# A layer norm's statistics, root and place in the order of four fused blocks on eight cores

## The chip, the cores and the metric

The kernel runs on the 8 cores of one Trainium2 chip, each core with 16 of the 128 sequences and no exchange between cores. The metric is the device time of the slowest core in microseconds (us). Three runs of the kernel before gave 356.66, 357.64 and 358.40 us; their median is 357.64 us.

## The reference

The reference applies four blocks in a row to `x` of 128 x 64 x 128 (in each, the layer norm of the running `x` is the input and a gated result is added):

```python
x = x + tanh(g_xattn[0]) * xattn_0(layernorm(x), ctx)      # 16 heads of 8
x = x + tanh(g_ffn[0])   * moe_0(layernorm(x))             # 32 experts of 64, 8 of 32 by groups, one shared
x = x + tanh(g_xattn[1]) * xattn_1(layernorm(x), ctx)      # 16 heads of 64
x = x + tanh(g_ffn[1])   * moe_1(layernorm(x))             # 8 experts of 512, 2 of 8
```

with `layernorm(x) = (x - mean) / sqrt(var + 1e-5)` over the last axis of 128.

## The kernel before

A core holds its tokens as 8 tiles of 128 (`NT`), in 4 pairs for the attentions and 2 groups of four tiles (n = 0, 1) for the experts. It runs four stages, `attention_0`, `experts_0`, `attention_1`, `experts_1`, each a block in which every engine has its own program, written out by hand, and semaphores join them. Within an engine the order of the text is the order of execution; a wait holds all that stands behind it. A stage's end joins all engines. Products are made from a rounded high part and a rest (three matmuls in place of one): ScalarE makes the high part of an activation, VectorE or GpSimd the low part; weights are split in the same way.

**The layer norm** (class `LayerNorm`, L46 to L116). VectorE takes statistics of a tile (`bn_stats`, L61: for even and odd columns a count, a mean and a sum of squares). `variance` (L63 to L77) joins the halves with seven small operations on all tiles of the call (L67, L68, L69, then L71, L72, L73, then L75), with a drain between the three groups. The root is either ScalarE's (`square_root` L79, then `over_root` with VectorE's reciprocal, at the start of the kernel) or VectorE's: `scale` (L107) is an integer guess (L92, L94) and three refinements of three operations each (L100, L102, L104). `normalized` (L112) then makes one operation a tile (L114). `variance` is called eight times: on 2 and 6 tiles at the kernel's start, and on 4 tiles in each later call.

**The first attention's end** (i = 3, the last pair). VectorE runs `softmax_shift(3, 0)` (row maximum L538, subtraction L540), the older denominators (L547, L549), an update of `x` (L556) and its statistics, then `variance` for tiles 0 to 3, then `softmax_shift(3, 1)`, `scale`, `f0.normalize` (z for the experts), the denominators of (3, 0), the low part of z (L155), the denominators of (3, 1), and the routing of the experts (`score_groups` to `over_their_sum`). ScalarE runs the exponential of (3, 1) behind the shift, then `keep_heads` (L640), the high part of the last weight chunk (L645), the high part of z, and the sigmoid (L225). GpSimd waits for the variance, makes the low part of a weight chunk (`weights_low(3)`, L483, three operands in SBUF), and then normalizes the probabilities (L468) as denominators come. TensorE turns z as soon as it is there, then makes the logits, and only then the last pair's products.

**The first experts.** 34 steps g = 17 n + j; in each TensorE makes gate (L874 to L876), the spread of the weights (L903), up, and the down product of step g - 4 (L893 to L895). VectorE makes `raised` (L1055) and `hidden` of the step before (L1037), and behind them one piece of other work a step: for n = 0 the refinement and z of group 1 (j = 0 to 3) and its routing (j = 9 to 14); for n = 1 the update of x (j = 6), `variance`, `guess` and the first refinement (all at j = 7), two more (j = 8, 9), and z for the next attention's queries (j = 9, 13). `spread` of a step waits for the `hidden` of two steps before it. GpSimd makes the low part of `hidden` (L966) in each step, and in some of them splits weights (L951; L959 and L961). TensorE turns group 1's z at n = 0, j = 5; the next attention's z at n = 1, j = 11; its queries' products come at j = 12 to 15.

**The second attention's end** (i = 3, `last`). VectorE computes the router's choice of two (`compare`, `count_before` L189 and L192, `choose_two` L198 to L289), updates x (L1218), and then makes the four low parts of the attended values (`output_low`, L1241), for which `output` (L1460 to L1462, 24 matmuls) waits. ScalarE's `tanh` (L294) stands between its two `output_high`. **The second experts' start**: TensorE turns the weights (L306), then the attended values (L1609); ScalarE first adds the bias to these (L1646) and stores the weights' rows (L313).

## Time and profile before

| | |
|---|---|
| three runs, median | 357.64 us |
| the profiled execution, its own time | 358.29 us |
| its span on the slowest core (core 5) | 356.5 us |
| spans of the eight cores | 351.7 to 356.5 us |
| mean granted clock of TensorE, by core | 0.953 to 0.966 |
| stages on core 5, by their first instruction | 0, 75.5, 167.9, 259.4 us |

The profile is of one execution and of its slowest core, core 5. A share of the clock of 1.00 is 2.4 GHz and 0.50 is 1.2 GHz. The times of a row are microseconds from the span's start; "idle before" names what ended the engine's wait. 1.8 us of the execution's own time lie outside the span.

### The profile page before, as it was taken

How to read it: one execution, taken by the hardware profiler on the slowest of the kernel's cores; microseconds unless marked ns; L12 is line 12 of the kernel's file. 1: busy time of each engine (PE TensorE's matmuls, PEld its weight loads, DVE VectorE, ACT ScalarE, POOL GpSimd, SP SyncE). 2: the span in 40 equal slices, each digit the busy share in tenths (PEclk: the TensorE clock that was granted, in tenths of full speed). 3: DMA queues.
4: the chain of work that ended last, by engine and by line, in shares of the span. 5: the costliest groups of instructions: out<-in, count | busy, mean ns of one | idle time of the engine just before them, and what ended most of it. 6: DMA issues, size and time to landing. Idle time of an engine off the chain costs nothing. (4 is left out here: it accounts for less than half of the span.)

```text
span 356.5 us, 7535 instructions; the slowest of 8 cores (351.7 to 356.5 us)
## 1 busy us (share of the span) xinstructions
PE 314.2 (88%) x2874; PEld 255.3 (72%) x2874; DVE 266.2 (75%) x555; ACT 214.3 (60%) x367; POOL 145.0 (41%) x127
## 2 busy tenths in 40 slices
PE   1769884799999997999989999989699999999994
PEld 0558663677876775786877988778668788888883
DVE  2766898868678558844698939899468898777876
ACT  2668873635764543554384673745487778778770
POOL 2278784404975997443445765644000000000000
PEclk9999997599999999899999999999699999999999
DMA  4850322000000200000411221200025000710000
GB/s 93 212 157 10 128 75 74 0 3 0 2 1 1 59 3 0 0 3 0 125 56 22 99 63 61 63 4 0 2 33 207 0 2 3 206 32 29 0 1 31
DMA packets 7572, 16.55 MB, mean 46 GB/s; under 512 B 2016, under 2 KB 2656, under 8 KB 7536
## 3 DMA queue, kind: packets, MB, share of 16 engines
q1 hardware_dynamic: 5952, 11.80, 11.7%
q0 software_dynamic: 1152, 4.19, 3.8%
q8 instruction: 23, 0.38, 0.5%
q10 hardware_dynamic: 432, 0.07, 0.1%
q14 instruction: 13, 0.11, 0.1%
HBM read 15.50 MB, written 0.56 MB: 45 GB/s over the span
## 5 line engine op out<-in xcount | busy, mean ns | idle before, releaser
L966 POOL TENSOR_TENSOR e_hidden_lo<-e_hidden,e_hidden_hi 128x512 fp32r<-128x512 f32 x32 | 41.9, 1309 | 36.4 <-ACT e_hidden_hi L990 36.3
L1684 DVE TENSOR_TENSOR e_hidden_lo<-e_active,e_hidden_hi 128x512 fp32r<-128x512 f32 x64 | 43.6, 690 | 12.9 <-ACT e_hidden_hi L1644 10.7
L1653 ACT ACTIVATE e_active<-work,b_sb 128x512 f32<-128x512 f32 x48 | 32.7, 686 | 13.7 <-PE work L1799 11.9
L1055 DVE TENSOR_TENSOR e_raised<-e_up,e_gated 128x512 f32<-128x512 f32 (+1 forms) x34 | 23.4, 690 | 21.5 <-PE e_up L876 16.0
L1000 ACT ACTIVATE e_gated<-e_gate 128x512 f32<-128x512 f32 (+1 forms) x34 | 20.2, 594 | 21.8 <-PE e_gate L876 21.7
L990 ACT ACTIVATE e_hidden_hi<-e_hidden 128x512 fp32r<-128x512 f32 x34 | 21.2, 627 | 19.1 <-DVE e_hidden L1037 19.0
L1644 ACT ACTIVATE e_hidden_hi<-e_active 128x512 fp32r<-128x512 f32 x48 | 29.9, 622 | 0.0
L1343 ACT ACTIVATE a_probs<-a_probs 128x1024 f32<-128x1024 f32 x8 | 8.5, 1060 | 22.5 <-DVE a_probs L1229 22.5
L1037 DVE TENSOR_TENSOR e_hidden<-e_spread,e_raised 128x512 f32<-128x512 f32 x32 | 21.8, 680 | 0.0
L468 POOL TENSOR_TENSOR a_probs<-a_probs,a_rden 128x1024 f32<-128x1024 f32 x8 | 15.2, 1900 | 13.3 <-DVE a_rden L549 13.2
L1797 PE MATMUL work<-zT_hi,w_hi 128*128 128x512 f32 x48 | 19.6, 408 | 0.1
L1798 PE MATMUL work<-zT_lo,w_hi 128*128 128x512 f32 x48 | 18.9, 393 | 0.0
L1799 PE MATMUL work<-zT_hi,w_lo 128*128 128x512 f32 x48 | 18.7, 391 | 0.0
L1196 POOL TENSOR_TENSOR w_lo<-a_staging,w_hi 128x1024 fp32r<-128x1024 f32 x6 | 14.3, 2387 | 8.9 <-issue 8.9
L733 PE MATMUL a_scores<-a_ks,a_qm 32*128 32x64 f32 x256 | 12.2, 345 | 5.2 <-DVE a_probs L540 3.1
L733 PEld LDWEIGHTS a_scores<-a_ks,a_qm 32*128 32x128 f32 x256 | 11.0, 251 | 8.0 <-issue 4.5
L1177 POOL TENSOR_TENSOR a_probs<-a_probs,a_rden 128x512 f32<-128x512 f32 x14 | 14.2, 1038 | 5.8 <-DVE a_rden L1236 5.8
L903 PE MATMUL e_spread<-weightsT,pick 128*128 128x512 f32 x32 | 13.3, 415 | 2.8 <-DVE e_hidden L1037 2.8
L538 DVE TENSOR_REDUCE a_top<-a_scores 128x16 f32<-128x1024 f32 x8 | 9.7, 1213 | 6.7 <-PE a_scores L733 6.5
L874 PE MATMUL e_gate<-zT_hi,w_hi 128*128 128x512 f32 (+1 forms) x34 | 14.3, 421 | 0.3 <-PEq L378 0.3
L893 PE MATMUL late<-e_hidden_hi,w_hi 128*128 128x512 f32 (+1 forms) x34 | 14.2, 417 | 0.2 <-DVE e_hidden_lo L1096 0.2
L745 PE MATMUL a_turned<-ident_sb,a_probs 128*128 128x128 f32 x64 | 11.2, 331 | 2.8 <-POOL a_probs L468 2.8
(278 smaller groups left out, 1003.2 us busy)
## 6 DMA issues: line engine op xcount, KB each, us to landing
a_staging<-in_w_moe POOLq DMA_DIRECT2D x8, 512.0 KB, 4.0
e_spread<-f_rows SPq DMA_DIRECT2D x16, 256.0 KB, 6.3
fa_q<-in_w_attn SPq DMA_DIRECT2D x4, 512.0 KB, 6.2
kept_staging<-in_w_moe SPq DMA_DIRECT2D x3, 640.0 KB, 4.9
a_staging<-in_w_moe SPq DMA_DIRECT2D x2, 640.0 KB, 4.8
out<-x_sb SPq DMA_DIRECT2D x2, 256.0 KB, 2.0
x_sb<-in_x SPq DMA_DIRECT2D x1, 384.0 KB, 6.6
ctxT_sb<-in_ctxT SPq DMA_DIRECT2D x1, 384.0 KB, 7.4
```

Of the source, the lines that this page charges most:

```text
L733: last = pe.matmul(scores[:, g, t, half, b, :], q, ks[rows, i % 2, 2 * t + b, :], start=True, stop=True)
L966: pool.tensor_tensor(hidden_lo[:, g % RING, :], hidden[:, g % RING, :], hidden_hi[:, g % RING, :].bitcast(F32), ALU.subtract).then_inc(hid ...
L990: act.activation(hidden_hi[:, g % RING, :], hidden[:, g % RING, :], ACT.Copy, bias=0.0).then_inc(hidden_hi_ready, 1)
L1000: act.activation(gated[0:m, g % 2, :], gate[0:m, g % 2, :], ACT.Silu, bias=0.0).then_inc(gated_ready, 1)
L1037: dve.tensor_tensor(hidden[:, g % RING, :], spread[:, j % 2, :], raised[:, g % 2, :], ALU.mult).then_inc(hidden_ready, 1)
L1055: dve.tensor_tensor(raised[0:m, g % 2, :], up[0:m, g % 2, :], gated[0:m, g % 2, :], ALU.mult).then_inc(raised_ready, 1)
L1644: act.activation(hidden_hi[:, g % RING, :], active[:, g % 4, :], ACT.Copy, bias=0.0).then_inc(hi_ready, 1)
L1653: act.activation(active[:, q % 4, :], up_bank(q), ACT.Gelu, bias=s.b1[:, q:q + 1]).then_inc(active_ready, 1)
L1684: dve.tensor_tensor(lo, active[:, g % 4, :], hi.bitcast(F32), ALU.subtract).then_inc(lo_ready, 1)
L1797: pe.matmul(up_bank(q), w_hi, z_hi, start=True, stop=False)
L1798: pe.matmul(up_bank(q), w_hi, z_lo, start=False, stop=False)
L1799: pe.matmul(up_bank(q), w_lo, z_hi, start=False, stop=True).then_inc(s.up_mm, 1)
```

## The change

It changes five places. `variance` aggregates each tile's statistics with one `bn_aggr` and adds epsilon in one operation over all tiles of the call; the mean is then read from the pair that `bn_aggr` writes. At the first attention's end the last maximum and subtraction stand ahead of the variance, the denominators of (3, 0) directly behind it, and the root is ScalarE's with one refinement by VectorE in place of the guess and three. In the first experts the chain for n = 1 is dealt out over j = 7 (variance), 8 (guess), 9 to 11 (refinements) and z at 11; the turn of z and the queries' products come one step later, the second turn stands behind one of the last down products, and GpSimd's weight splits stand one or two steps earlier. At the second attention's end the low parts stand ahead of `choose_two`, the third early up product behind the weighted values, and `tanh` behind both `output_high`. The second experts turn the attended values first.

```diff
     def variance(self, dve, k, n):
-        r = slice(k, k + n)
-        mean_even, mean_odd = self.stats[:, r, 1], self.stats[:, r, 4]
-        dve.drain()
-        dve.tensor_tensor(self.mean[:, r], mean_even, mean_odd, ALU.add)
-        dve.tensor_tensor(self.rstd[:, r], mean_even, mean_odd, ALU.subtract)
-        dve.tensor_tensor(self.var[:, r], self.stats[:, r, 2], self.stats[:, r, 5], ALU.add)
-        dve.drain()
...
+        dve.drain()
+        for t in range(k, k + n):
+            dve.bn_aggr(self.moments[:, t, :], self.stats[:, t, :])
+        dve.drain()
+        dve.tensor_scalar(self.var[:, k:k + n], self.moments[:, k:k + n, 1], 1.0, EPS, ALU.mult, ALU.add).then_inc(self.variance_ready, 1)
         dve.drain()
...
+                softmax_shift(i, 1)
                 if i == N - 1:
                     s.ln.variance(dve, 0, 4)
-                softmax_shift(i, 1)
-                if i < N - 1:
-                    denominators(i, 0)
-            s.ln.scale(dve, 0, 4)
+                denominators(i, 0)
+            s.ln.over_root(dve, 0, 4, 2)
+            s.ln.refine(dve, 0, 4)
             f0.normalize(dve, 0)
-            denominators(N - 1, 0)
             f0.low_part(dve, 0, front)
...
                 exponential(i, 1)
                 if i < N - 1:
                     weights_high(i)
+            s.ln.square_root(act, 0, 4, 2)
             keep_heads(N - 2, 1)
...
-                if n == 1 and 12 <= j < 16:
-                    next_q(j - 12)
+                if n == 1 and j >= 13:
+                    next_q(j - 13)
...
-                if n == 1 and j == 11:
+                if n == 1 and j == 12:
                     pe.wait_ge(x_new, 1)
                     fa.turn_z(pe, 0, turned)
-            pe.wait_ge(fa.q_ready, 4)
-            fa.turn_z(pe, 1, turned)
             for g in range(STEPS - LAG, STEPS):
                 down_product(g)
+                if g == STEPS - LAG:
+                    pe.wait_ge(fa.q_ready, 4)
+                    fa.turn_z(pe, 1, turned)
...
-                if 3 <= g < 7:
-                    weights_low(g - 3)
-                if g in (7, 8):
-                    attention_parts(*fourths[g - 7])
-                if 14 <= g < 24:
-                    attention_parts(*fourths[g - 12])
+                if 2 <= g < 6:
+                    weights_low(g - 2)
+                if 6 <= g < 9:
+                    attention_parts(*fourths[g - 6])
+                if 12 <= g < 21:
+                    attention_parts(*fourths[g - 9])
...
                     if j == 7:
                         s.ln.variance(dve, 0, 4)
+                    if j == 8:
                         s.ln.guess(dve, 0, 4)
-                    if j in (7, 8, 9):
+                    if j in (9, 10, 11):
                         s.ln.refine(dve, 0, 4)
-                    if j == 9:
+                    if j == 11:
                         fa.normalize(dve, 0)
-                    if j == 11:
+                    if j == 12:
                         fa.low_part(dve, 0, turned[:, 0:2 * P])
-                    if j == 13:
+                    if j == 14:
                         fa.normalize(dve, 1)
...
                     f1.compare_logits(dve)
-                    f1.count_before(dve)
-                    f1.choose_two(dve)
                 if i > 0:
                     update(i - 1)
...
-                    output_low(i, 0, 0)
-                    output_low(i, 0, 1)
+                    f1.count_before(dve)
+                    for t in range(2):
+                        for b in range(2):
+                            output_low(i, t, b)
+                    f1.choose_two(dve)
                     f1.weigh_two(dve, 0)
-                    output_low(i, 1, 0)
-                    output_low(i, 1, 1)
...
-                if last:
-                    f1.tanh(act, 0)
...
                 output_high(i, 1)
+                if last:
+                    f1.tanh(act, 0)
...
-                if last:
-                    pe.wait_ge(f1.read_logits, 1)
-                    s.up_product(pe, 0, 2)
                 weigh_values(i, 0)
...
                 weigh_values(i, 1)
+                if last:
+                    pe.wait_ge(f1.read_logits, 1)
+                    s.up_product(pe, 0, 2)
...
                         if q == 0:
+                            turn_attended()
                             f1.turn_weights(pe, 0, for_weights)
-                            turn_attended()
```

ScalarE's copies for the next attention (`fa.keep_q`, `fa.high_part`) move by one step with TensorE's.

## Rows read from the trace of the kernel before

**Rows 1.** The page, part 1: busy time of each engine.

```profile
PE 314.2 (88%) x2874; PEld 255.3 (72%) x2874; DVE 266.2 (75%) x555; ACT 214.3 (60%) x367; POOL 145.0 (41%) x127
```

**Rows 2.** The timeline of TensorE: start us, us, instruction, idle before and its releaser.

```profile
59.46 1.60 PE L770 MATMUL late<-a_v_in,a_heads 128*64 128x64 f32 x16 [4.34 <-ACT a_heads L640]
...
87.67 0.66 PE L145 MATMUL e_turned<-ident_sb,z 128*128 128x128 f32 x4 [0.30 <-DVE z L114]
...
143.16 0.50 PE L903 MATMUL e_spread<-weightsT,pick 128*128 128x512 f32 x1 [2.62 <-DVE e_hidden L1037]
...
191.30 0.41 PE L345 MATMUL late<-ident_sb,fa_z 128*128 128x128 f32 x2 [0.47 <-DVE fa_z L114]
...
253.68 0.55 PE L1460 MATMUL late<-a_o_hi,attn_hi 128*128 128x256 f32 x1 [3.32 <-DVE a_o_lo L1241]
```

**Rows 3.** Windows: us, busy time of each engine, granted clock (PEclk), DMA.

```profile
140.40:143.20 2.80, 0.18 (x2) 0.04 (x1) 2.38 (x7) 0.06 (x1) 0.72 (x1) 1.00 0.00 0
143.20:147.10 3.90, 3.90 (x10) 3.07 (x11) 3.38 (x9) 1.68 (x3) 2.54 (x2) 0.56 0.00 0
...
250.40:253.70 3.30, 0.02 (x1) 0.05 (x1) 3.05 (x8) 2.76 (x6) 0.00 (x0) 0.87 0.00 0
253.70:258.90 5.20, 5.20 (x24) 5.15 (x24) 0.00 (x0) 0.00 (x0) 0.00 (x0) 0.50 0.00 0
```

**Rows 4.** The timeline of VectorE at the first attention's end.

```profile
50.76 1.11 DVE L67 TENSOR_TENSOR ln_mean<-ln_stats 128x4 f32<-128x4 f32 x1
...
51.86 2.87 DVE L69 TENSOR_TENSOR ln_var<-ln_stats 128x4 f32<-128x4 f32 x1
...
55.52 1.23 DVE L538 TENSOR_REDUCE a_top<-a_scores 128x16 f32<-128x1024 f32 x1 [0.16 <-issue]
...
60.10 0.16 DVE L100 SCALAR_TENSOR_TENSOR ln_step<-ln_rstd 128x4 f32<-128x4 f32 x1
...
60.82 1.11 DVE L114 TENSOR_SCALAR z<-x_sb,ln_mean,ln_rstd 128x128 f32<-128x128 f32 x4
```

**Rows 5.** The timeline of GpSimd over the same stretch.

```profile
51.80 2.90 POOL L483 TENSOR_TENSOR w_lo<-kept_staging,w_hi 128x1280 fp32r<-128x1280 f32 x1
55.44 2.88 POOL L483 TENSOR_TENSOR w_lo<-a_staging,w_hi 128x1280 fp32r<-128x1280 f32 x1 [0.74 <-DVE ln_var L75]
63.46 1.90 POOL L468 TENSOR_TENSOR a_probs<-a_probs,a_rden 128x1024 f32<-128x1024 f32 x1 [5.14 <-DVE a_rden L549]
```

**Rows 6.** The timeline of ScalarE over the same stretch.

```profile
58.08 1.06 ACT L634 ACTIVATE a_probs<-a_probs 128x1024 f32<-128x1024 f32 x1 [4.34 <-DVE a_probs L540]
...
64.24 1.28 ACT L225 ACT_TABLE_LOAD   x1
```

**Rows 7.** The timeline of VectorE in the first experts.

```profile
85.52 2.10 DVE L114 TENSOR_SCALAR z<-x_sb,ln_mean,ln_rstd 128x128 f32<-128x128 f32 x4
...
134.34 0.87 DVE L61 BATCH_NORM_STATS2 ln_stats<-x_sb 128x6 f32<-128x128 f32 x4
...
136.50 0.98 DVE L67 TENSOR_TENSOR ln_mean<-ln_stats 128x4 f32<-128x4 f32 x1
```

**Rows 8.** The timeline of GpSimd in the first experts: a weight split.

```profile
90.80 0.89 POOL L951 TENSOR_TENSOR w_lo<-kept_staging,w_hi 128x320 fp32r<-128x320 f32 x1
```

**Rows 9.** The timeline of TensorE at the first experts' end.

```profile
164.10 0.40 PE L895 MATMUL late<-e_hidden_hi,w_lo 128*128 128x512 f32 x1
...
167.17 0.39 PE L895 MATMUL late<-e_hidden_hi,w_lo 64*128 64x512 f32 x1
```

**Rows 10.** The timeline of VectorE at the second attention's end.

```profile
248.61 0.42 DVE L198 TENSOR_REDUCE rank_place<-larger 128x32 f32<-128x256 f32 x1
...
250.00 0.48 DVE L1218 SCALAR_TENSOR_TENSOR x_sb<-late,gates_sb,x_sb 128x256 f32<-128x256 f32 x1
...
252.25 1.28 DVE L1241 TENSOR_TENSOR a_o_lo<-a_scores,a_o_hi 128x512 fp32r<-128x512 f32 x2
```

**Rows 11.** The timeline of TensorE at the second experts' start.

```profile
259.46 0.67 PE L306 MATMUL e_out_e<-ident_sb,f_weights 128*8 128x128 f32 x4 [0.32 <-PEq L1122]
```

More of the change, by code:

```diff
@@ L55, in __init__ @@
         self.stats = ctx.enter_context(nc.sbuf_tensor("ln_stats", [P, NT, 6], F32))
-        self.mean, self.var, self.step, self.rstd = [ctx.enter_context(nc.sbuf_tensor("ln_" + name, [P, NT], F32))
-                                                     for name in ("mean", "var", "step", "rstd")]
+        self.moments = ctx.enter_context(nc.sbuf_tensor("ln_moments", [P, NT, 2], F32))
+        self.var, self.step, self.rstd = [ctx.enter_context(nc.sbuf_tensor("ln_" + name, [P, NT], F32))
+                                                     for name in ("var", "step", "rstd")]
     def statistics(self, dve, k, n):
@@ L63, in variance @@
     def variance(self, dve, k, n):
-        r = slice(k, k + n)
-        mean_even, mean_odd = self.stats[:, r, 1], self.stats[:, r, 4]
         dve.drain()
-        dve.tensor_tensor(self.mean[:, r], mean_even, mean_odd, ALU.add)
-        dve.tensor_tensor(self.rstd[:, r], mean_even, mean_odd, ALU.subtract)
-        dve.tensor_tensor(self.var[:, r], self.stats[:, r, 2], self.stats[:, r, 5], ALU.add)
+        for t in range(k, k + n):
+            dve.bn_aggr(self.moments[:, t, :], self.stats[:, t, :])
         dve.drain()
-        dve.tensor_scalar(self.mean[:, r], self.mean[:, r], 0.5, None, ALU.mult)
-        dve.tensor_tensor(self.rstd[:, r], self.rstd[:, r], self.rstd[:, r], ALU.mult)
-        dve.tensor_scalar(self.var[:, r], self.var[:, r], 1.0 / D, EPS, ALU.mult, ALU.add)
-        dve.drain()
-        dve.scalar_tensor_tensor(out=self.var[:, r], in0=self.rstd[:, r], scalar=0.25, in1=self.var[:, r],
-                                 op0=ALU.mult, op1=ALU.add).then_inc(self.variance_ready, 1)
+        dve.tensor_scalar(self.var[:, k:k + n], self.moments[:, k:k + n, 1], 1.0, EPS, ALU.mult, ALU.add).then_inc(self.variance_ready, 1)
         dve.drain()
@@ L113, in normalized @@
         for t in range(n):
-            last = dve.tensor_scalar(z[:, t, :], self.s.x[:, k + t:k + t + 1, :], self.mean[:, k + t:k + t + 1],
+            last = dve.tensor_scalar(z[:, t, :], self.s.x[:, k + t:k + t + 1, :], self.moments[:, k + t, 0:1],
                                      self.rstd[:, k + t:k + t + 1], ALU.subtract, ALU.mult)
@@ L1004, in _ @@
                     hidden_high(g - 2)
-                if n == 1 and 12 <= j < 16:
-                    fa.keep_q(act, 0, j - 12, turned[:, :])
+                if n == 1 and j >= 13:
+                    fa.keep_q(act, 0, j - 13, turned[:, :])
                 if n == 0 and j == 6:
@@ L1012, in _ @@
                     f0.keep_weights(act, 1, turned[:, :])
-                if n == 1 and j == 11:
+                if n == 1 and j == 12:
                     fa.high_part(act, 0, turned[:, 0:2 * P])
```

## The prediction

> **What bounds the kernel now.** I read the page first: TensorE is busy for 88% of the span [rows 1]. So I looked in its timeline for what it waits for, since only there can a change of the other engines' order give time back; then at the granted clock around each wait; then at the timelines of VectorE, GpSimd and ScalarE over the same stretches. The reader is to see five waits, all of which end on a step of the chains that this change touches [rows 2]: 4.34 us at the first attention's end (behind it ScalarE, held by VectorE's late shift), 0.30 us for z in the first experts, 2.62 us in their second half, 0.47 us for z in the second attention, and 3.32 us for the low parts at the second attention's end. Two of them cost twice. After the 2.62 us the clock stands at 0.56 of full for 3.90 us, and after the 3.32 us at 0.50 for 5.20 us [rows 3]: full work at half rate. Before both it stood at 1.00, and TensorE had done 0.18 us and 0.02 us of work in the wait.
>
> What makes VectorE late is to be seen in its small operations. An operation on four numbers takes 0.16 us (at 60.10 [rows 4]), but the first sum of `variance` took 1.11 us and the third 2.87 us, the latter ending at 54.73, where GpSimd's weight split of 51.80 to 54.70 ends [rows 4, 5]. So an operation of VectorE with its operands in SBUF waits until GpSimd's operation is over. The statistics themselves (0.87 us for four) do not show such a wait [rows 7].
>
> **The change, part by part.** The sum is made against the profiled execution (358.29 us; span 356.5 us, 1.8 us around it), which stands 0.65 us above the median of the three runs; I take the sum off the median.
>
> *Aggregation.* Eight calls drop seven operations and take one `bn_aggr` a tile and one more operation. No row shows `bn_aggr`. It reads six numbers, so it is nearest to the small operations, 0.16 us; the other end is a `bn_stats`, 0.87 / 4 = 0.22 us [rows 4, 7]. At either price a call of four stays within about a microsecond; I take no gain and no loss for it by itself, and keep a longer price as a rival. It reads one tensor, as `bn_stats` does, so I take it as not held. The epsilon operation I take as held, as the normalizations are (below).
>
> *First attention's end.* The variance started at 50.76 [rows 4]. Now the maximum and the shift start there; they took from 55.52 until the exponential could start at 58.08 [rows 4, 6], about 2.5 us, so the shift is done at 53.3. ScalarE's idle time before 58.08 began at 53.74, so its exponential (1.06 us) runs from there to 54.8, a table load of 1.28 us [rows 6] to 56.1, and the root to 56.3. VectorE's epsilon operation is held until GpSimd's split ends at 54.70, which the table load covers. The added wait for the root holds on VectorE: z, its low part, the last denominators (GpSimd waits for them) and the routing; they stood behind the guess before. ScalarE's added wait holds the heads, the last weight chunk and the high part of z, and is over when the load is. The reciprocal ends at 56.7. But GpSimd has started its next split when the variance came, at about 54.9, and holds the pair's operands for 2.88 us, to 57.8; and as the denominators of (3, 0) now stand earlier, its normalization of 1.90 us [rows 5] follows at once, to 59.7. The refinement costs 0.72 us unheld (60.10 to 60.82 [rows 4]). One of its operations passes between GpSimd's two, as one did at 51.84; the others come after 59.7, and z (1.11 us) is there at about 61.3, against 61.93: 0.6 us. Unheld it would be 56.7 + 0.72 + 1.11 = 58.6, 3.3 us; held a little longer, nothing. I take **-0.6**, nearest to the waits of rows 4.
>
> The ScalarE page of the Trainium skill (ScalarE: Activation LUTs, "What ACT_TABLE_LOAD costs") puts a change of table sets at 2.66 us with the drain, and would have exponentials and roots kept apart. By it the root would be 1.4 us later and the term about -0.4 in place of -0.6; the load in rows 6 shows 1.28 us and nothing after it.
>
> *First experts, n = 0.* GpSimd's weight pieces come a step earlier. The first now follows the low part of step 2 without a gap, just where VectorE makes z. That z took 2.10 us, of which 1.0 us is hold (1.11 us unheld [rows 4, 7]), and TensorE already waits 0.30 us for it [rows 2]. A piece of 0.89 us [rows 8] more in GpSimd's queue holds it again: between 0 and +0.9, I take **+0.6**, as one of the four operations passes between.
>
> *First experts, n = 1.* At j = 7 VectorE had variance, guess and refinement in one step, with GpSimd's splits beside them: the first sum alone took 0.98 us [rows 7]. TensorE lost 2.62 us and then 3.90 x (1 - 0.56) = 1.7 us [rows 2, 3]: 4.3 us. Now each step has a piece of 0.3 to 0.8 us, and the splits end three steps earlier, so only the low part of `hidden` can hold a piece. The spread of a step needs the `hidden` of two steps before, and between VectorE's and TensorE's step there are some two microseconds. Bounds: 0 and -4.3; I take **-4.3**, since no piece is as long as that distance.
>
> *The turn of z.* z comes at the end of j = 11 and TensorE turns it at the end of j = 12; before there were two steps between. Behind a refinement, z's second operation starts about when GpSimd's next low part does. If held, TensorE waits about 1.4 us; if not, nothing. I take **+0.4**.
>
> *The experts' end.* After the third matmul of step 30's down product (164.10) the three products left need 9 x 0.23 us, or 2.1 us, and end at 166.4; the last ended at 167.17 + 0.23 = 167.4 [rows 9], waiting for low parts. The queries' last product now stands ahead, and fills this: **-0.9**. The wait for its copy, between two down products, holds three of them; ScalarE makes that copy behind two short steps, so I cost it at nothing. SP's one load and GpSimd's splits come earlier and nobody waits for them.
>
> *Second attention, i = 0.* The refinements run unheld there, but variance is held; fewer held operations bring z forward, and TensorE waits 0.47 us for it [rows 2]: **-0.5**, between 0 and that.
>
> *Second attention's end.* From 248.61 to 250.00 VectorE chose two, and its last low parts ended at 253.53 [rows 10]; the 1.4 us now stand behind the low parts, and the output starts at 252.3 in place of 253.68: **-1.4**. `choose_two`, `tanh` and the next table load then lie beside the output; if that ran at full clock they would set the stage's end, at about 255.3. The wait shrinks to some 2.0 us. The clock kept in waits of 0.47 us and fell in one of 2.62 us; 2.0 is nearer to the latter, so I take the output at half rate as before, **0**, with -2.2 (258.9 - 1.4 - 255.3) as the other end.
>
> *Second experts.* TensorE turned the weights (0.67 us, from 259.46 [rows 11]) while ScalarE made the attended values. Now it waits first, and ScalarE's copy of the weights comes later: between 0 and +0.67, I take **+0.3**.
>
> Sum: -0.6 + 0.6 - 4.3 + 0.4 - 0.9 - 0.5 - 1.4 + 0.3 = **-6.4 us**; from the median 357.64, 351.2 us (from the profiled execution 351.9).
>
> **The rivals.**
> 1. *The clock stays up* at the second attention's end: 351.2 - 2.2 = 349.0. For it: a shorter wait. Against: rows 3 show it fall in a wait that is not much longer. Chance 0.28.
> 2. *The turn of z waits in full*, and the clock falls behind it: +1.0 and +1.7, 353.9. For it: the narrow distance above. Against: such a wait is short. 0.13.
> 3. *VectorE's root chain is not held* in the first attention: 351.2 - 2.7 = 348.5. Against it stand rows 4 and 5. 0.06.
> 4. *The dealt chain does not do what it says*: each piece waits for GpSimd's low part of that step, VectorE falls behind step by step, and the stall comes back at j = 10 or 11: +4.3 and +0.9, 356.4, no change that can be seen. 0.07.
> 5. *Slower: aggregation is dear.* It stands thirty times in the kernel, and in series: six in the first call, four in each later one but the first. At 1 us each the start loses 5.5 us, the first experts get some 4 us of stall back, and the ends of both attentions and the second experts lose 2 to 3 us each: about 367. It decides from about 0.4 us, twice the dearest row that is near. 0.04.
>
> **How the numbers follow.** The forecast has 0.42. A measurement can tell about 0.5% from no change, 1.8 us: below 355.85 is faster, above 359.4 slower. Faster are the forecast and rivals 1 to 3: 0.42 + 0.28 + 0.13 + 0.06 = 0.89; the same is rival 4, 0.07; slower is rival 5, 0.04. The range reaches down to rival 1 with part of rival 3 (347.5) and up over rival 2 with the bounds of the small terms (354.8).
>
> **What would show it.** In the changed profile: no wait over 1 us for `hidden` in the second half of the first experts, and a clock of 1.00 there; z at the first attention's end at about 61.3, its refinement stretched by GpSimd; TensorE's wait before the output some 2 us, and the clock behind it at 0.50 or 1.00; a wait for the turn of z between 0 and 1.4 us. Wrong would be a `bn_aggr` of over 0.4 us, or a stall that only moved to j = 9 to 11.

## The result and the profile after

The changed kernel takes 347.67 us (median of four runs, 347.23 to 348.18) beside 357.64 us of the kernel before: a ratio of 0.9724, with an interval of 0.969 to 0.9758. (A fourth run of the kernel before took 364.35 us, in a slower state that some executions of any kernel are in, and such runs are left out here and below.) The result is 3.5 us below the forecast of 351.2 us and just inside the range, which ends at 347.5. By the number alone the third rival (348.5 us) is nearest, but what the profile shows is the first (349.0 us): the clock stays up at the second attention's end.

The page's first line, to be set beside [rows 1]: TensorE's busy time fell by 6.2 us and VectorE's by 6.9 us.

```profile
PE 308.0 (89%) x2874; PEld 250.4 (72%) x2874; DVE 259.3 (75%) x532; ACT 215.8 (62%) x369; POOL 145.1 (42%) x127
```

TensorE's timeline on the slowest core of the changed kernel (core 2), with the waits that answer to [rows 2]:

```profile
55.22 0.97 PE L763 MATMUL late<-a_v_in,a_heads 128*64 128x64 f32 x16 [1.40 <-ACT a_heads L632]
59.77 1.12 PE L138 MATMUL a_scores<-ident_sb,z 128*128 128x128 f32 x4 [3.59 <-DVE z L107]
...
86.11 0.66 PE L138 MATMUL e_turned<-ident_sb,z 128*128 128x128 f32 x4 [0.92 <-DVE z L107]
...
145.43 0.41 PE L338 MATMUL e_turned<-ident_sb,fa_z 128*128 128x128 f32 x2
...
229.17 0.63 PE L138 MATMUL work<-ident_sb,z 128*128 128x128 f32 x4 [1.41 <-DVE z L107]
...
245.28 0.36 PE L1454 MATMUL late<-a_o_hi,attn_hi 128*128 128x256 f32 x1 [1.65 <-DVE a_o_lo L1236]
...
249.18 0.44 PE L1603 MATMUL late<-ident_sb,e_attended_T 128*128 128x128 f32 x2 [0.83 <-ACT e_attended_T L1640]
```

The wait of 2.62 us for `hidden` is gone, and so are the 0.47 us for z in the second attention. At the second attention's end 1.65 us are left of 3.32. New are 0.92 us for the second z (0.30 before) and 0.83 us ahead of the second experts, and the wait for z's turn in the second attention has grown from 0.87 to 1.41 us. The first attention's 4.34 and 0.92 us became 1.40 and 3.59 us. The windows over three of these places (as [rows 3]) show the clock:

```profile
57.82:59.77 1.95, 0.00 (x1) 0.01 (x1) 1.74 (x6) 1.27 (x1) 0.45 (x1) 0.98 0.00 0
59.77:61.72 1.95, 1.11 (x4) 0.71 (x4) 0.00 (x0) 0.80 (x2) 0.00 (x0) 0.50 0.00 0
...
140.00:146.00 6.00, 6.00 (x28) 4.69 (x27) 5.05 (x14) 2.78 (x6) 3.49 (x3) 1.00 0.00 0
...
243.47:245.28 1.81, 0.16 (x1) 0.03 (x1) 1.81 (x4) 0.44 (x1) 0.00 (x0) 1.00 0.00 0
245.28:248.35 3.07, 3.06 (x24) 2.86 (x24) 1.13 (x6) 1.72 (x3) 0.00 (x0) 1.00 0.00 0
```

It stays at 1.00 where `hidden` used to be late, and in the output at the second attention's end, which now takes 3.07 us instead of 5.20. At the first attention's end it falls behind the wait for z, as it did before.

VectorE and GpSimd at the first attention's end and in the first experts (as [rows 4, 5, 7]):

```profile
52.00 0.38 DVE L67 BATCH_NORM_AGGREGATE ln_moments<-ln_stats 128x2 f32<-128x6 f32 x4
52.46 0.98 DVE L69 TENSOR_SCALAR ln_var<-ln_moments 128x4 f32<-128x4 f32 x1
...
55.26 1.17 DVE L93 SCALAR_TENSOR_TENSOR ln_step<-ln_rstd 128x4 f32<-128x4 f32 x1
56.50 1.78 DVE L95 TENSOR_TENSOR ln_step<-ln_step,ln_var 128x4 f32<-128x4 f32 x1
58.36 0.16 DVE L97 SCALAR_TENSOR_TENSOR ln_rstd<-ln_step,ln_rstd 128x4 f32<-128x4 f32 x1
58.60 1.11 DVE L107 TENSOR_SCALAR z<-x_sb,ln_moments,ln_rstd 128x128 f32<-128x128 f32 x4
...
83.40 2.66 DVE L107 TENSOR_SCALAR z<-x_sb,ln_moments,ln_rstd 128x128 f32<-128x128 f32 x4
...
144.68 0.60 DVE L107 TENSOR_SCALAR fa_z<-x_sb,ln_moments,ln_rstd 128x128 f32<-128x128 f32 x2
```

```profile
50.49 2.92 POOL L476 TENSOR_TENSOR w_lo<-kept_staging,w_hi 128x1280 fp32r<-128x1280 f32 x1
53.51 2.89 POOL L476 TENSOR_TENSOR w_lo<-a_staging,w_hi 128x1280 fp32r<-128x1280 f32 x1
56.36 1.91 POOL L461 TENSOR_TENSOR a_probs<-a_probs,a_rden 128x1024 f32<-128x1024 f32 x1
...
145.11 1.31 POOL L960 TENSOR_TENSOR e_hidden_lo<-e_hidden,e_hidden_hi 128x512 fp32r<-128x512 f32 x1 [1.01 <-ACT e_hidden_hi L984]
```

An operation of VectorE is called held below when it ends only with the GpSimd operation that runs beside it. Four `bn_aggr` take 0.38 us beside GpSimd's split of 50.49, which doesn't hold them; the addition of epsilon behind them (0.98 us) is held to its end. The refinement reads as forecast: its first operation (1.17 us) ends when the split of 53.51 does, the second (1.78 us) when the normalization of 56.36 does, the third takes 0.16 us. The second z takes 2.66 us instead of 2.10, held by the moved weight piece. The attention's z at 144.68 took 0.60 us for two tiles: GpSimd's low part, which began at 145.11, came too late to hold it.

**Stage by stage.** The slowest core of each run is another one, so I set means over the eight cores beside each other. Each stage runs from the start of one row of TensorE's timeline to that of the next: the last turn (transposition) of probabilities ahead of z, which is meant by "the turn" below, z's turn, the first gate product, the second attention's first product, z's turn there, the output after the last wait, the first turn of the second experts, the end. From one core to another a stage differs by 0.1 us at most in the second and the sixth column, and in the fourth outside `before` and `deal_only` (0.33 and 0.29 us). In the fifth and the last column the cores of one run spread by up to 1.3 us, so smaller differences there rest on the means.

| us, mean of 8 cores | to the turn | to z | to experts 1 | to attention 2 | to z | to output | to experts 2 | to the end | span |
|---|---|---|---|---|---|---|---|---|---|
| before | 49.75 | 10.09 | 13.16 | 92.38 | 68.18 | 17.54 | 5.18 | 97.52 | 353.79 |
| changed | 49.50 | 9.18 | 13.53 | 88.03 | 67.50 | 16.11 | 3.85 | 96.86 | 344.55 |
| agg_only | 49.35 | 9.08 | 13.64 | 91.95 | 67.46 | 17.58 | 4.89 | 96.85 | 350.81 |
| deal_only | 49.56 | 10.09 | 13.14 | 90.06 | 68.29 | 17.54 | 4.67 | 97.46 | 350.81 |
| both | 49.51 | 7.55 | 12.58 | 87.56 | 67.38 | 16.11 | 3.87 | 96.84 | 341.41 |

The change is worth 9.2 us on the mean: 4.4 in the first experts, 0.7 and 1.4 in the second attention, 1.3 in its output, 0.7 in the second experts, 0.5 at the first attention's end and behind it, and 0.25 ahead of that end. The slowest core gained 10.5 us (356.5 to 346.0); the kernel before had a core that lay 2.7 us above its mean, 2.15 us of it before the first row of the table.

### The profile page after: what moved, and what is told of

Its sections match the earlier page's. It is cut to its first block and busy times, and to the rows that moved or that the text cites. A ratio compares the mean times of both kernels' runs of the same rounds, so it can differ in the third digit from the quotient of the medians.

```text
span 346.0 us, 7499 instructions; the slowest of 8 cores (342.6 to 346.0 us)
## 1 busy us (share of the span) xinstructions
PE 308.0 (89%) x2874; PEld 250.4 (72%) x2874; DVE 259.3 (75%) x532; ACT 215.8 (62%) x369; POOL 145.1 (42%) x127
## 5 line engine op out<-in xcount | busy, mean ns | idle before, releaser
L726 PEld LDWEIGHTS a_scores<-a_ks,a_qm 32*128 32x128 f32 x256 | 10.0, 230 | 7.8 <-issue 4.4
L726 PE MATMUL a_scores<-a_ks,a_qm 32*128 32x64 f32 x256 | 11.1, 322 | 5.1 <-DVE a_probs L533 3.1
L888 PE MATMUL late<-e_hidden_hi,w_lo 128*128 128x512 f32 (+1 forms) x34 | 13.4, 395 | 0.0
```

Source lines behind the costliest of these rows:

```text
L726: last = pe.matmul(scores[:, g, t, half, b, :], q, ks[rows, i % 2, 2 * t + b, :], start=True, stop=True)
```

## The experiments

### Aggregated statistics alone

`agg_only` is the kernel before with `variance` alone changed, the seven operations replaced by these:

```diff
     def variance(self, dve, k, n):
...
+        for t in range(k, k + n):
+            dve.bn_aggr(self.moments[:, t, :], self.stats[:, t, :])
+        dve.tensor_scalar(self.var[:, k:k + n], self.moments[:, k:k + n, 1], 1.0, EPS, ALU.mult, ALU.add)
```

> The kernel before with the aggregated variance alone, all orders as before. Theory: the chain at step 7 of the first experts keeps its length over GpSimd's splits and shrinks by 1 to 2 us, so the wait of 2.62 us goes down to about 1 us and the clock may stay; 0.5 us at the second attention's start; nothing at the first attention's end, since the variance still stands ahead of the shift there and its last operation is held: 353 to 356 us. Rival (aggregation alone removes the stall): 352.8 us with no wait for hidden over 0.2 us. Rival (each held operation costs the same as ever): 357 us.

354.32 us, a ratio of 0.9924 (0.9896 to 0.9951). The total was expected (353 to 356 us), its parts were not. VectorE and GpSimd at the first attention's end, and VectorE in the first experts:

```profile
49.87 0.65 DVE L69 TENSOR_SCALAR ln_var<-ln_moments 128x4 f32<-128x4 f32 x1
...
53.46 2.77 DVE L87 TENSOR_SCALAR ln_rstd<-ln_rstd 128x4 int32<-128x4 int32 x1
...
58.46 1.12 DVE L107 TENSOR_SCALAR z<-x_sb,ln_moments,ln_rstd 128x128 f32<-128x128 f32 x4
...
110.10 1.20 DVE L249 TENSOR_TENSOR f_masked<-f_masked,f_total 128x128 f32<-128x128 f32 x1 [0.45 <-issue]
```

```profile
50.45 2.91 POOL L476 TENSOR_TENSOR w_lo<-kept_staging,w_hi 128x1280 fp32r<-128x1280 f32 x1
53.31 2.90 POOL L476 TENSOR_TENSOR w_lo<-a_staging,w_hi 128x1280 fp32r<-128x1280 f32 x1
61.10 1.90 POOL L461 TENSOR_TENSOR a_probs<-a_probs,a_rden 128x1024 f32<-128x1024 f32 x1 [4.90 <-DVE a_rden L542]
...
109.86 1.29 POOL L959 TENSOR_TENSOR e_hidden_lo<-e_hidden,e_hidden_hi 128x512 fp32r<-128x512 f32 x1 [1.45 <-ACT e_hidden_hi L983]
```

The variance now has one operation that can be held, and it gets in ahead of the split of 50.45 (0.65 us). All nine operations of the refinement run unheld behind the split that ends at 56.21, since the normalization only starts at 61.10. So z comes 9.08 us behind the turn: 1.0 us earlier than before, and as early as in the changed kernel with its new order and its new root. The gains of 0.7 us in the second attention (67.46) and in the second experts (96.85) are all of the changed kernel's gains there.

In the first experts only 0.4 us came of it. TensorE's waits there:

```profile
112.81 0.50 PE L896 MATMUL e_spread<-weightsT,pick 128*128 128x512 f32 x1 [1.05 <-DVE e_hidden L1030]
...
140.88 0.50 PE L896 MATMUL e_spread<-weightsT,pick 128*128 128x512 f32 x1 [1.33 <-DVE e_hidden L1030]
...
148.04 0.39 PE L356 MATMUL e_turned<-fa_zT_hi,attn_hi 128*128 128x256 f32 x1 [0.56 <-DVE fa_zT_lo L349]
```

The 2.62 us became 1.33 and 0.56 us, with the clock at 1.00 behind them, and the wait of 1.05 us is a new one. Ahead of it VectorE stood still for 0.45 us without a releaser (the row at 110.10), and so the multiplication behind it met GpSimd's low part and took 1.20 us; in the changed kernel the same multiplication took 0.29 us.

### The first experts alone, and their chain undealt

`deal_only` is the kernel before with the changed `experts_0`; `undealt` is the changed kernel with this put back:

```diff
                     if j == 7:
                         s.ln.variance(dve, 0, 4)
-                    if j == 8:
                         s.ln.guess(dve, 0, 4)
-                    if j in (9, 10, 11):
+                    if j in (7, 8, 9):
                         s.ln.refine(dve, 0, 4)
-                    if j == 11:
+                    if j == 9:
                         fa.normalize(dve, 0)
```

> The kernel before with the changes inside the first experts alone (dealt chain, turn and queries a step later, GpSimd's splits earlier, the second turn of z between the last down products); the variance keeps its seven operations, and both attentions and the second experts are as before. Theory (dealing does it, aggregation is not needed there): the variance of seven operations stands alone in its step, some 1.7 us unheld and up to 1 us held, TensorE waits 0 to 0.5 us for hidden, the clock stays at 1.00, and the stage takes 88.0 to 88.6 us on each core in place of 92.4: 353 us. Rival (seven held operations still stall it): a wait of 1 to 2.6 us at step 8, with the clock's fall 355 to 357 us.

> The changed kernel with the chain in the first experts' second half put back in its old steps (variance, guess and one refinement at step 7, two more at 8 and 9, z at 9); aggregated statistics and GpSimd's earlier splits stay. Theory (dealing is what removes the stall): about 1.9 us of small operations in one step, and up to 1.3 us of hold by GpSimd's low part: TensorE waits 0.5 to 2 us for hidden, and 1.7 us more if the clock falls: 348.2 to 351.4 us. Rival (shorter statistics and the free GpSimd remove it, dealing adds nothing): no wait over 0.2 us there, 347.7 us.

`deal_only`: 354.10 us, 0.9913 (0.9886 to 0.9939). There is no wait for `hidden` any more, and the clock stays. But the stage takes 90.06 us, not 88.0 to 88.6:

```profile
147.28 0.41 PE L345 MATMUL e_turned<-ident_sb,fa_z 128*128 128x128 f32 x2 [1.70 <-DVE fa_z L114]
```

```profile
135.59 1.26 DVE L69 TENSOR_TENSOR ln_var<-ln_stats 128x4 f32<-128x4 f32 x1
...
145.59 1.55 DVE L114 TENSOR_SCALAR fa_z<-x_sb,ln_mean,ln_rstd 128x128 f32<-128x128 f32 x2
```

```profile
145.71 1.35 POOL L967 TENSOR_TENSOR e_hidden_lo<-e_hidden,e_hidden_hi 128x512 fp32r<-128x512 f32 x1 [0.70 <-ACT e_hidden_hi L991]
```

What was forecast as the risk of the turn of z is here in full: z started at 145.59, GpSimd's low part at 145.71, z's second operation was held, and TensorE waited 1.70 us for it, on all eight cores (1.69 to 1.74). The phase of the two engines decides this, and it is moved by whatever shortens a step before.

`undealt`: 350.53 us, 0.9816 (0.9785 to 0.9848); its first experts take 89.43 us, 1.4 more than in the changed kernel, with two waits for `hidden`:

```profile
140.37 0.50 PE L896 MATMUL e_spread<-weightsT,pick 128*128 128x512 f32 x1 [0.43 <-DVE e_hidden L1031]
...
145.77 0.50 PE L896 MATMUL e_spread<-weightsT,pick 128*128 128x512 f32 x1 [0.53 <-DVE e_hidden L1031]
```

So dealing is worth 1.4 us when the statistics are aggregated and the splits are out of the way. (The rest of its longer time lies in the second attention's output, where the clock fell on three cores.) From `agg_only` (91.95 us) to `undealt` it is 2.5 us: GpSimd's earlier splits and the later turns and queries, which no run takes apart, and the wait of 1.05 us that `undealt` does not have.

### The first attention's end

`guess_root` is the changed kernel with VectorE's guess and three refinements back; `late_den` puts the denominators behind z; `split_late` also puts GpSimd's last weight split behind the normalization:

```diff
# guess_root
-            s.ln.over_root(dve, 0, 4, 2)
-            s.ln.refine(dve, 0, 4)
+            s.ln.scale(dve, 0, 4)
...
-            s.ln.square_root(act, 0, 4, 2)
# late_den
-                denominators(i, 0)
+                else:
+                    denominators(i, 0)
...
             f0.normalize(dve, 0)
+            denominators(N - 1, 0)
# split_late, also
                     pool.wait_ge(s.ln.variance_ready, 3)
-                    weights_low(i)
                 normalize(i, 0)
+                if i == N - 1:
+                    weights_low(i)
```

> The changed kernel with the root at the first attention's end made by VectorE again (guess and three refinements in place of ScalarE's root, a reciprocal and one refinement); the order around it stays. Theory (the chain is held by GpSimd's split and normalization, which end at about 56.4 and 58.3): two operations pass in their gaps and nine are left behind 58.3, some 2.2 us, so z comes 1.9 us later: 349.6 us. Rival (the held time covers the longer chain, and the root with its table load buys nothing): 347.7 us.

> The changed kernel with the last round's first denominators put behind z, so that GpSimd's normalization of 1.9 us doesn't run beside the refinement. Theory (that normalization holds the refinement from 56.5 to 58.3): the three operations run unheld from 56.4 on and z comes about 1.6 us earlier, TensorE's wait of 3.59 us shrinks to 2.0: 346.1 us. Rival (the last split of the weights is the real hold, or another wait takes its place, such as the turn of the probabilities that now are normalized later): 347.7 us or more.

> The changed kernel with the denominators behind z, and also GpSimd's last weight split (2.9 us) behind that normalization, so that nothing of GpSimd runs beside the refinement. Theory (any GpSimd operation holds it): the three operations of the refinement run unheld from about 0.15 us behind the reciprocal, z comes 1.2 us earlier than with the denominators alone moved, from 7.55 to about 6.3 us behind the turn of the last probabilities; of this 0.6 us show at the stage's end, as ScalarE's copy of the weights then stands in the way of z's copy: 345.7 us. Rival (the hold was over anyway): 7.5 us behind the turn, 346.3 us.

VectorE in `guess_root`, then in `late_den`:

```profile
55.07 1.37 DVE L85 TENSOR_SCALAR ln_rstd<-ln_var 128x4 int32<-128x4 int32 x1
56.52 1.78 DVE L87 TENSOR_SCALAR ln_rstd<-ln_rstd 128x4 int32<-128x4 int32 x1
...
60.52 1.12 DVE L107 TENSOR_SCALAR z<-x_sb,ln_moments,ln_rstd 128x128 f32<-128x128 f32 x4
```

```profile
55.62 1.24 DVE L93 SCALAR_TENSOR_TENSOR ln_step<-ln_rstd 128x4 f32<-128x4 f32 x1
...
57.40 1.11 DVE L107 TENSOR_SCALAR z<-x_sb,ln_moments,ln_rstd 128x128 f32<-128x128 f32 x4
```

`guess_root` (351.08 us, 0.9841, 0.9822 to 0.9859): z is turned 11.09 us behind the turn, 1.9 us later than in the changed kernel, as expected, and 1.0 us later than before the change. Two held operations eat the time until 58.30, and nine are left. So in this order ScalarE's root is needed. (Its time is 1.5 us above the 349.6 expected: its first experts take 88.95 us instead of 88.03, for the reason told in the last section.) `late_den` (346.34 us, 0.9709, 0.9676 to 0.9742): one operation is held, until 56.86, and z comes 7.55 us behind the turn, 1.6 us earlier, as expected. `split_late` (346.42 us, 0.9701, 0.9673 to 0.973): nothing of the refinement is held, z comes at 6.48 us; but the way from there to the experts grew from 12.48 to 13.67 us, so the earlier z was worth nothing.

The order of the change thus took with one hand what it gave with the other: to z, the root by ScalarE saved 1.9 us, and the denominators moved ahead of z cost 1.6 us, since they started the normalization that holds the refinement. What counts is the start of the experts, from the turn: 22.71 us in the changed kernel, 23.78 in `guess_root` and 20.03 in `late_den`. There the root is worth 1.1 us, and the moved denominators cost 2.7.

ScalarE's table load behind the last exponential, in the changed kernel:

```profile
53.39 1.28 ACT L74 ACT_TABLE_LOAD   x1
54.69 0.20 ACT L74 ACTIVATE ln_step<-ln_var 128x4 f32<-128x4 f32 x1
```

The root begins 0.02 us behind the load. From the load's start to the root it is 1.30 us. The Trainium skill (ScalarE: Activation LUTs, "What ACT_TABLE_LOAD costs") puts every switch to another set at 2.66 us with a drain; that is not what this trace shows, and the measured 1.30 us stand.

### The clock at the second attention's end

`choose_back` puts the choice of two ahead of the low parts again; `up2_back` puts the third up product ahead of the values; `choose_fill` is `choose_back` with nine products in TensorE's wait that nobody reads:

```diff
# choose_back
                     f1.compare_logits(dve)
+                    f1.count_before(dve)
+                    f1.choose_two(dve)
...
-                    f1.count_before(dve)
                     for t in range(2):
...
-                    f1.choose_two(dve)
# choose_fill, also
                     pe.wait_ge(f1.read_logits, 1)
+                    for _ in range(9):
+                        pe.matmul(s.up_bank(2), s.w_hi[:, 2 * P:3 * P], s.zT_hi[:, 0, :], start=True, stop=True)
                     s.up_product(pe, 0, 2)
```

> The changed kernel with only the order of VectorE at the second attention's end undone: counting and choosing two stand ahead of the four low parts again. Theory (the wait's length decides the clock): choosing takes about 1.4 us, so TensorE's wait before the output grows from 1.65 to about 3.0 us, the clock behind it falls on most cores to 0.5, and the output takes about 5.2 instead of 3.0 us: +1.4 +2.2 = +3.6, about 351.3 us. Rival (the clock stays up because a product now stands behind the values, so that TensorE has worked shortly before): +1.4 alone, 349.1 us, and 1.00 behind the wait.

> The changed kernel with only TensorE's third up product of the second experts put back ahead of the weighing of the values. The values come 0.7 us later and nothing fills the wait: it grows from 1.65 to about 2.4 us. Theory of the forecast (a wait of 2 us and more is like the 2.62 us in which the clock fell): output 0.6 us later and 2.2 us longer, about 350.5 us. Rival (such a wait is still short enough): +0.6 alone, 348.3 us, clock 1.00 in the output.

> The changed kernel with the old order of VectorE at the second attention's end (a wait of 3.0 us, behind which the clock fell on all eight cores), and nine products of TensorE that nobody reads put into that wait, ahead of the third up product: 2.1 us of work, which changes no other engine's order. Theory (the clock follows what TensorE itself did in the wait): the wait left is about 0.9 us, the clock stays at 1.00 on all eight cores, the output takes 3.0 us, and the stretch from the output's start to the second experts 3.9 in place of 5.4 us on each core: about 349.2 us. Rival (it is something else in this stretch, such as the start of the output itself): the clock falls as without the products, 351 us.

350.93 us (0.9826, 0.9794 to 0.9859), 349.74 us (0.9789, 0.9759 to 0.982) and 349.42 us (0.9805, 0.9768 to 0.9843). The windows over wait and output, of `choose_back` and then of `choose_fill`:

```profile
243.90:247.09 3.19, 0.19 (x1) 0.03 (x1) 3.06 (x8) 2.07 (x4) 0.00 (x0) 1.00 0.00 0
247.09:251.80 4.71, 4.60 (x24) 4.39 (x24) 0.00 (x0) 0.00 (x0) 0.00 (x0) 0.64 0.00 0
```

```profile
245.00:246.07 1.07, 0.12 (x1) 0.03 (x1) 1.02 (x3) 0.00 (x0) 0.00 (x0) 1.00 0.00 0
246.07:249.20 3.13, 3.07 (x24) 2.86 (x24) 0.00 (x0) 0.00 (x0) 0.00 (x0) 1.00 0.00 0
```

With the same order on VectorE and the output at the same distance from z's turn (17.47 and 17.48 us), the clock fell on all eight cores when TensorE waited 3.0 us, and on none when all but 0.95 us of the wait was filled; from the output to the second experts it took 5.38 and 3.84 us on the mean. So the clock follows what TensorE itself did ahead of the output. I counted, for each kernel, the cores on which the clock was below 1.00 in the output:

| wait, us | kernels | cores with a fallen clock |
|---|---|---|
| 0.95 | choose_fill | 0 of 8 |
| 1.65 | changed, guess_root, late_den, pool_back, undealt, both, split_late, best | 0, 1, 2, 1, 3, 0, 1, 3 of 8 |
| 2.39 | up2_back | 4 of 8 |
| 3.0 | choose_back | 8 of 8 |
| 3.3 | before, agg_only, deal_only | 6, 8, 7 of 8 |

It is no sharp bound: with a wait of 1.65 us the clock fell on 11 of 64 cores, and on each it costs about 1.5 us (5.42 instead of 3.85 us to the second experts). What decides it on one core and not on the next was not found. How far it falls differs too: behind the same wait of 3.3 us the six cores of `before` took 5.78 us to the second experts, the eight of `agg_only` 4.82 to 4.93. In `up2_back` both the theory and its rival were right, on four cores each.

### GpSimd's weight pieces, and a kernel of what was found

`pool_back` puts the pieces back behind steps 3 to 6; `both` is `pool_back` and `late_den`; `best` has `both` and `split_late`, ScalarE's last weight copy behind z's copies, and the guess at step 7 with refinements at 8 to 10.

```diff
# pool_back
-                if 2 <= g < 6:
-                    weights_low(g - 2)
-                if 6 <= g < 9:
-                    attention_parts(*fourths[g - 6])
-                if 12 <= g < 21:
-                    attention_parts(*fourths[g - 9])
+                if 3 <= g < 7:
+                    weights_low(g - 3)
+                if g in (7, 8):
+                    attention_parts(*fourths[g - 7])
+                if 12 <= g < 22:
+                    attention_parts(*fourths[g - 10])
```

> The changed kernel with GpSimd's four weight pieces of the first experts back behind steps 3 to 6, the attention's splits behind 7, 8 and 12 to 21. Theory (the moved piece holds the second z): z takes 2.1 instead of 2.66 us and TensorE waits 0.3 instead of 0.92 us for it, -0.6: 347.1 us. Rival (the splits that end one step later hold the chain of the other half, or the down products wait for the weight pieces): 347.7 us or more.

> The changed kernel with the denominators behind z and GpSimd's weight pieces back behind steps 3 to 6. Theory: the two gains are in different stages and add, -1.6 and -0.6: 345.5 us. Rival: one or both don't show, 346.1 to 347.7 us.

> All that the runs so far point to, in one kernel: the changed kernel with the denominators and the last weight split behind z, ScalarE's last weight copy behind z's copies, GpSimd's weight pieces back behind steps 3 to 6, and the guess at step 7 with the refinements at 8 to 10, so that z stands alone in step 11. Theory: about 1.2 us less than the kernel with the denominators and the weight pieces moved (345.75): 344.5 us, and no wait for the turn of z on any core. Rival (moved splits hold the routing or the later step of z costs what it saves): 345.7 us or more.

`pool_back`: 347.96 us (0.9753, 0.9738 to 0.9769), no gain. The second z came earlier on all cores (the wait is 0.36 us), and on five the stage takes 87.55 to 87.60 us. On the other three it takes 88.63 to 88.67: the attention's z met the low part there and TensorE waited 1.11 us for it. VectorE on such a core (core 1):

```profile
141.23 1.68 DVE L107 TENSOR_SCALAR fa_z<-x_sb,ln_moments,ln_rstd 128x128 f32<-128x128 f32 x2
```

`both`: 345.75 us (0.9688, 0.967 to 0.9707), with 7.55 us and 87.56 us in the two stages: the gains add, and its span's mean is 3.1 us below the changed kernel's, where 2.2 were expected: the denominators are worth more at the start of the experts than at z. That none of its cores shows the 1.11 us of `pool_back`, with the same weight pieces, goes with the phase of the two engines again: in `pool_back` the low part began 0.31 to 0.33 us behind z's start on the three cores that held it and 0.34 to 0.37 us on the five that did not, in `both` 0.34 to 0.36 us on all eight. The two intervals against the kernel before overlap, so the runs alone don't tell `both` from the changed kernel.

`best`: 346.24 us (0.9691, 0.9666 to 0.9716). It is not better than `both`. VectorE and GpSimd behind the first attention's z:

```profile
63.25 2.12 DVE L176 TENSOR_TENSOR equal<-f_groups 128x256 f32<-128x256 f32 x1
```

```profile
60.14 2.91 POOL L476 TENSOR_TENSOR w_lo<-a_staging,w_hi 128x1280 fp32r<-128x1280 f32 x1
63.00 2.09 POOL L461 TENSOR_TENSOR a_probs<-a_probs,a_rden 128x1024 f32<-128x1024 f32 x1
```

z came 1.1 us earlier, and the split that was moved out of its way now delays the last normalization to 63.00, which holds the routing to 65.09 (2.12 us for an operation that takes 0.41 in `both`); the way to the experts takes 13.63 us instead of 12.58. The chain in its new steps cost 0.8 us as well (88.34 instead of 87.56), with a wait of 0.4 us where guess and variance share a step.

## Why the prediction was right and wrong

The mean over the cores fell by 9.2 us where the sum had 6.4. Of these 2.8 us, 1.6 are the clock in the second attention's output together with the second experts' start, 0.7 lie in the second experts and 0.25 ahead of the first attention's end, where the sum had no term; the terms of the first attention, the first experts and the second attention up to its output are each within 0.2 us. The largest part is thus the clock, where rival 1 came true and not the forecast; the number alone would not tell it from rival 3.

- **First attention's end (-0.6).** To z it was -0.9, of which 0.4 was given back on the way to the experts; together -0.5, near the term. (On that way TensorE's clock is at 0.50, as it was before.) The path was as forecast: root behind the table load, one operation through, the others behind the normalization. But the step "I take no gain and no loss for it by itself", said of aggregation, failed here: `agg_only` has the whole gain without the new order. The forecast saw the refinement held in the new order, and did not ask what a short variance does in the old one. Rival 3 (not held) has no support: `late_den` and `split_late` show what the holds cost.
- **The rest of aggregation.** This is the same failed step. It gave 0.7 us in the second attention, where the forecast had -0.5 under another heading, and 0.7 us in the second experts, where it had nothing. In the second experts no GpSimd operation runs, so nothing is held there. Of their 0.7 us 0.3 are a wait for z's low part, in the kernel before (core 5) and in the changed one (core 2):

```profile
279.40 1.06 PE L162 MATMUL late<-f_router,zT 128*128 128x8 f32 x8 [0.72 <-DVE zT_lo L155]
```

```profile
268.77 1.06 PE L155 MATMUL late<-f_router,zT 128*128 128x8 f32 x8 [0.40 <-DVE zT_lo L148]
```

It is 0.61 to 0.75 us on every core of `before` and `deal_only`, and 0.35 to 0.41 on every core of the twelve kernels with `bn_aggr`. The other 0.4 us add up behind it without a wait, and the cores of the kernel before differ by more than that there (97.03 to 98.09 us to the end); that they come of the change is not shown.

- **First experts.** Second z +0.6: the wait grew from 0.30 to 0.92 us. Stall -4.3: no wait for `hidden`, clock at 1.00. Turn of z +0.4: it was about 0.1 here (TensorE's last product ahead of it started at 145.10, the turn at 145.43), and 1.1 and 1.7 us in `pool_back` and `deal_only`. The term stood between its two real values, 0 and 1 to 1.7, of which the phase of GpSimd's low part picks one. Tail -0.9: from the last product in the loop to the second attention it takes 3.99 us (157.48 to 161.47) instead of 4.70 (163.18 to 167.88), -0.7. The sum was -4.2, the stage shows -4.35. Rival 2 and rival 4 have no support.
- **Second attention's end (-1.4, clock 0).** The output starts 1.43 us earlier, measured from z's turn. The forecast laid that on the choice of two. `up2_back` (16.63 us) shows that without the moved product only 0.9 of it are left, and `choose_back` (17.47 us) that the product without the choice gives 0.1: the 1.4 us need both, and the forecast had not counted the product. The step that failed is "2.0 is nearer to the latter, so I take the output at half rate as before": the wait was 1.65 us, and the clock stayed on all eight cores. The six cores that had lost it gained 1.9 us there (5.78 to 3.85), the two that had kept it lost 0.5. Such a wait keeps the clock on most cores but not on all, so rival 1 was rightly a chance and not a certainty.
- **Second experts' start (+0.3).** Those two cores show it: 0.83 us of wait instead of 0.32, +0.5.
- **The slowest core.** The sum was made on a core 2.7 us above the mean of its execution. In the changed kernel's execution the slowest core lies 1.45 us above the mean: this is 1.3 us of the 10.5. Ahead of the turn the cores spread differently in each execution (the latest of them is 2.15 us behind the mean in `before`, 0.7 in `deal_only`), so I don't count it as a gain of the change.
- **Rival 5.** Four `bn_aggr` at 0.38 us are below the nearest row taken (0.16 each), and there are 32 of them, not thirty.

## What to carry to other kernels

When a chain of small operations competes with another engine for operands, cut the number of operations before you move them: every operation is one more chance to be held, and a short chain can pass whole between two long ones. When you move work ahead, follow what it releases: the denominators moved ahead of z released the normalization that then held z. A wait of TensorE is priced with the clock behind it: `choose_fill` gave back 1.5 us of a core's span against `choose_back` with work that nobody reads, though the output started no earlier. Shortening the wait gave both, the earlier start and, on most cores, the clock.

## What the runs showed of the hardware

Operations of the same size differ in whether GpSimd holds them: beside a running GpSimd operation `bn_aggr` took 0.38 us for four, a reciprocal 0.12 us and a row maximum its usual 1.23 us [rows 4, 5], while operations on four numbers with two tensors, or from SBUF to SBUF with constants, took 0.65 to 2.77 us in the rows above in place of some 0.16. The Trainium skill (SBUF — State Buffer, "Who interferes with whom") says that GpSimd and VectorE share a port pair under an exclusive lock, and that a VectorE instruction contends for it when it has two SBUF inputs or runs in a two-port mode, but not with one SBUF input outside these modes. The rows agree with that.

VectorE sometimes stands still for 0.37 to 0.50 us with no releaser. In `agg_only` (110.10) and `guess_root` (111.81) this is ahead of the same multiplication of the routing (L249), and both times that multiplication then met GpSimd and cost TensorE about 1.05 us, on all eight cores. The kernel before has such pauses at three other operations, on all its cores too; in the changed kernel none reaches 0.3 us. What this pause is was not tried.
